# Far rows gathered by ranges of 768 nodes with a shared half slot, and the copies of the sums on one engine

### Which function is being tuned?

```python
h = jnp.maximum(_layernorm(x, axis=-1), 0.0)
messages = h[src] @ W + b
out = segment_sum(messages, dst)
deg = clip(segment_sum(ones, dst), 1.0, None)
result = x + out / deg[:, None]
```

### What was edited?

The far edges are now counted in pairs of windows, 768 nodes, with 3 slots of 128 and half a slot of 64 for each. The two halves of a step share the seventh slot: partitions 0 to 63 for the first pair, 64 to 127 for the second. So a step has 7 gathers and 19 tiles to normalize. Which slot can reach which nodes is bounded by constants, checked in the setup (`TESTS`); an input outside them would take the general path at the kernel's end, as one outside the old bounds did. For a pair the products with hit matrices are 360 and 216 columns wide in the first window, and 264, 384 and 150 in the second, where they were 384 and 216 in each. The DVE writes 7 hit matrices for a step instead of 8; the odd slot's statistics read it twice by a broadcast. All four copies of the sums are in ACT's program. The setup's tables come in 2 blocks of 66 rows instead of 3 of 88, each row with 449 entries instead of 257.

```diff
-SLOTS = 2
+PAIR = 2 * WINDOW
 GROUP = 4
-SKIP = 56
-DVE_COPY = 1
+PAIRS_STEP = GROUP // 2
+FULL = 3
+SHARED = FULL * PAIRS_STEP
+HALF = P // 2
+PACKED = FULL * P + HALF
+
+END0 = 120
+SKIP1 = 56
+END1 = 88
+SKIP3 = 78
+FAR_SLOTS = ((0, 1), (2, SHARED), (3, 4), (5,))
 RING = 3
-TABLE_ROWS = 88
+TABLE_ROWS = 66
...
-    WINDOWS = STEPS * GROUP
-    BLOCKS = WINDOWS // TABLE_ROWS
-    BLOCK_STEPS = TABLE_ROWS // GROUP
-    assert BLOCKS * TABLE_ROWS == WINDOWS and STEPS % RING == 0
-    PACKED = SLOTS * P
-    LIST_ROWS = 126 * 400
+    PAIRS = STEPS * PAIRS_STEP
+    BLOCKS = PAIRS // TABLE_ROWS
+    BLOCK_STEPS = TABLE_ROWS // PAIRS_STEP
+    assert BLOCKS * TABLE_ROWS == PAIRS and STEPS % RING == 0
...
-    GS = GROUP * SLOTS
+    GS = SHARED + 1
     LN = GT + GS
-    LATE = P - SKIP
+    MID0 = TILES * (P - SKIP1)
+    MID1 = TILES * END1
...
-        hit0 = sb("hit0", [P, RING, GROUP, TILES, P])
-        hit1 = sb("hit1", [P, RING, GROUP, TILES, LATE])
+        hit0 = sb("hit0", [P, RING, PAIRS_STEP, TILES, END0])
+        hit1 = sb("hit1", [P, RING, PAIRS_STEP, MID0 + MID1])
+        hit2 = sb("hit2", [P, RING, PAIRS_STEP, TILES, P])
+        hit3 = sb("hit3", [P, RING, TILES, P - SKIP3])
...
                 for k in range(0, GS, 2):
-                    last = dve.bn_stats(stats[:, r, GT + k:GT + k + 2, :].rearrange("p k c -> p (k c)"),
-                                        rows[:, :, k:k + 2])
+                    pair = rows[:, :, k:k + 2] if k + 1 < GS else rows[:, :, k:k + 1].to_broadcast([P, D, 2])
+                    last = dve.bn_stats(stats[:, r, GT + k:GT + k + 2, :].rearrange("p k c -> p (k c)"), pair)
                 return last
...
+            def compare(out, nodes, r, slot):
+                return dve.tensor_scalar(out, nodes, far_n[:, r, slot:slot + 1], None, ALU.is_equal)
+
             def early_hits(r, w):
-                dve.tensor_scalar(hit0[:, r, w], node_no[:, :, :], far_n[:, r, SLOTS * w:SLOTS * w + 1], None,
-                                  ALU.is_equal)
+                a, bank = divmod(w, 2)
+                if bank == 0:
+                    compare(hit0[:, r, a], node0[:, :, :], r, FULL * a)
+                elif a == 0:
+                    compare(hit3[:, r], node3[:, :, :], r, SHARED)
 
             def late_hits(r, w):
-                dve.tensor_scalar(hit1[:, r, w], node_late[:, :, :], far_n[:, r, SLOTS * w + 1:SLOTS * w + 2],
-                                  None, ALU.is_equal).then_inc(hits_ready, 1)
+                a, bank = divmod(w, 2)
+                if bank == 0:
+                    last = compare(hit1[:, r, a], node1[:, :], r, FULL * a + 1)
+                else:
+                    last = compare(hit2[:, r, a], node2[:, :, :], r, FULL * a + 2)
+                last.then_inc(hits_ready, 1)
...
-            def copy_zT(it, r, first):
-                s = it * RING + r
-                dve.wait_ge(z_ready, s * GROUP + DVE_COPY + 1)
-                if not first:
-
-                    dve.wait_ge(m_ready, (s - 1) * GROUP + DVE_COPY + 1)
-                dve.tensor_copy(zT[:, DVE_COPY, :], ps[0:A, DVE_COPY, 0:WINDOW]).then_inc(zT_copied, 1)
...
                         hits(*after, 0)
                     if old:
                         finish(*before, 1)
-                    copy_zT(it, r, first and r == 0)
...
             def copy_zT(s, w, first):
-                if w == DVE_COPY:
-                    return
                 act.wait_ge(z_ready, s * GROUP + w + 1)
...
-                        for t in range(SLOTS):
-                            k = GT + w * SLOTS + t
-                            act.activation(h[:, r, k, 0:D], x_far[:, r, w * SLOTS + t, :], ACT.Relu,
+                        for slot in FAR_SLOTS[w]:
+                            k = GT + slot
+                            act.activation(h[:, r, k, 0:D], x_far[:, r, slot, :], ACT.Relu,
                                            bias=L[:, 2, k:k + 1], scale=L[:, 1, k:k + 1])
...
-                if w == DVE_COPY:
-                    pe.wait_ge(zT_copied, s + 1)
-                else:
-                    pe.wait_ge(zT_ready, s * (GROUP - 1) + w + (w < DVE_COPY))
+                pe.wait_ge(zT_ready, s * GROUP + w + 1)
...
-                pe.matmul(ps[0:A, w, 0:WINDOW], h[:, r, GT + w * SLOTS, :], hit0[:, r, w].rearrange("p t n -> p (t n)"),
-                          start=False, stop=False)
-                pe.matmul(ps[0:A, w, 0:WINDOW].rearrange("p (t n) -> p t n", t=TILES)[:, :, SKIP:],
-                          h[:, r, GT + w * SLOTS + 1, :], hit1[:, r, w],
-                          start=False, stop=True).then_inc(z_ready, 1)
+                a, bank = divmod(w, 2)
+                Z = ps[0:A, w, 0:WINDOW].rearrange("p (t n) -> p t n", t=TILES)
+                k = GT + FULL * a
+                if bank == 0:
+                    pe.matmul(Z[:, :, 0:END0], h[:, r, k, :], hit0[:, r, a], start=False, stop=False)
+                    pe.matmul(Z[:, :, SKIP1:], h[:, r, k + 1, :],
+                              hit1[:, r, a, 0:MID0].rearrange("p (t n) -> p t n", t=TILES),
+                              start=False, stop=True).then_inc(z_ready, 1)
+                else:
+                    mine = slice(a * HALF, (a + 1) * HALF)
+                    pe.matmul(Z[:, :, 0:END1], h[:, r, k + 1, :],
+                              hit1[:, r, a, MID0:].rearrange("p (t n) -> p t n", t=TILES), start=False, stop=False)
+                    pe.matmul(Z[:, :, :], h[:, r, k + 2, :], hit2[:, r, a], start=False, stop=False)
+                    pe.matmul(Z[:, :, SKIP3:], h[mine, r, GT + SHARED, :], hit3[mine, r],
+                              start=False, stop=True).then_inc(z_ready, 1)
```

More of the change, by code:

```diff
@@ L42 @@
 WINDOW = TILES * P
-SLOTS = 2
+PAIR = 2 * WINDOW
 GROUP = 4
-SKIP = 56
-DVE_COPY = 1
+PAIRS_STEP = GROUP // 2
[8 more added lines that the diff above has]
+FAR_SLOTS = ((0, 1), (2, SHARED), (3, 4), (5,))
 RING = 3
-TABLE_ROWS = 88
+TABLE_ROWS = 66
+TESTS = 6
 EDGE_ROWS = 120
@@ L65, in gnn_layer @@
     BACK = STEPS * STEP - N
-    WINDOWS = STEPS * GROUP
-    BLOCKS = WINDOWS // TABLE_ROWS
-    BLOCK_STEPS = TABLE_ROWS // GROUP
-    assert BLOCKS * TABLE_ROWS == WINDOWS and STEPS % RING == 0
-    PACKED = SLOTS * P
-    LIST_ROWS = 126 * 400
+    PAIRS = STEPS * PAIRS_STEP
+    BLOCKS = PAIRS // TABLE_ROWS
+    BLOCK_STEPS = TABLE_ROWS // PAIRS_STEP
+    assert BLOCKS * TABLE_ROWS == PAIRS and STEPS % RING == 0
+    LIST_ROWS = 126 * 401
     assert LIST_ROWS >= FAR + PACKED + 1
     GT = GROUP * TILES
-    GS = GROUP * SLOTS
+    GS = SHARED + 1
     LN = GT + GS
-    LATE = P - SKIP
+    MID0 = TILES * (P - SKIP1)
+    MID1 = TILES * END1
+    FAULTS = 3 + BLOCKS * TESTS
+    TURNS = 2 * (FULL + PAIRS_STEP)
     EDGE_TILES = E // EDGE_ROWS
@@ L93, in gnn_layer @@
         later = sb("later", [P, P])
-        node_no = sb("node_no", [P, TILES, P])
-        node_late = sb("node_late", [P, TILES, LATE])
+        node0 = sb("node0", [P, TILES, END0])
+        node1 = sb("node1", [P, MID0 + MID1])
+        node2 = sb("node2", [P, TILES, P])
+        node3 = sb("node3", [P, TILES, P - SKIP3])
         Waug = sb("Waug", [A, A])
@@ L99, in gnn_layer @@
         dump_row = sb("dump_row", [P, 1])
-        zeros = sb("zeros", [P, 800])
+        zeros = sb("zeros", [P, 802])
         c_pool = sem("c_pool")
@@ L108, in gnn_layer @@
         far_n = sb("far_n", [P, RING, GS])
-        stats = sb("stats", [P, RING, LN, 3])
+        stats = sb("stats", [P, RING, LN + 1, 3])
         ln = sb("ln", [P, RING, 3, LN])
         h = sb("h", [P, RING, LN, A])
-        hit0 = sb("hit0", [P, RING, GROUP, TILES, P])
-        hit1 = sb("hit1", [P, RING, GROUP, TILES, LATE])
+        hit0 = sb("hit0", [P, RING, PAIRS_STEP, TILES, END0])
+        hit1 = sb("hit1", [P, RING, PAIRS_STEP, MID0 + MID1])
+        hit2 = sb("hit2", [P, RING, PAIRS_STEP, TILES, P])
+        hit3 = sb("hit3", [P, RING, TILES, P - SKIP3])
         zT = sb("zT", [A, GROUP, WINDOW])
@@ L129, in gnn_layer @@
         zT_ready = sem("zT_ready")
-        zT_copied = sem("zT_copied")
         m_ready = sem("m_ready")
@@ L169, in gnn_layer @@
         gap = early_sb("gap", [SEG_ROWS, 2, SEGS])
-        faults = early_sb("faults", [P, 10])
+        faults = early_sb("faults", [P, FAULTS + 1])
         signs = early_sb("signs", [TABLE_ROWS, BLOCKS, SEGS * SEG_ROWS], mybir.dt.bfloat16)
@@ L184, in gnn_layer @@
         wedge = early_sb("wedge", [TABLE_ROWS, BLOCKS, 2, PACKED + 1])
-        wtest = early_sb("wtest", [TABLE_ROWS, BLOCKS, 4])
+        wtest = early_sb("wtest", [TABLE_ROWS, BLOCKS, TESTS])
         dst_loaded = sem("dst_loaded")
@@ L389, in _ @@
             pool.tensor_scalar(rev_pos[:, :], rev_pos[:, :], float(1 << SRC_BITS), None, ALU.mult).then_inc(c_pool, 1)
-            link(pool.tensor_scalar(late[:, :], base[:, :], float(WINDOWS - GROUP), float(-BACK), ALU.is_ge, ALU.mult))
```

(89 more changed lines are left out.)

### What did one profiled run look like?

One profiled execution on the slowest core, in us unless ns is written; L12 is line 12 of the kernel. 1 busy time (PEld: TensorE's weight loads), 2 busy tenths in 40 slices (PEclk: granted clock), 3 DMA queues, 4 the chain that ended last, 5 costly groups with the idle time before them and its releaser, 6 DMA issues.

```text
span 764.7 us, 15088 instructions
## 1 busy us (share of the span) xinstructions
PE 583.3 (76%) x3472; PEld 468.1 (61%) x3472; DVE 638.7 (84%) x2693; ACT 587.9 (77%) x1602; POOL 551.8 (72%) x584
## 2 busy tenths in 40 slices
PE   2001389988888888888888888888888888888997
PEld 2000267776666676766667666666667666766775
DVE  7984578898888888988888898888888897988885
ACT  3100478888888889888888888888888887988886
POOL 4377777777777777777777777777777777777760
PEclk9555599999999999999999999999999999999999
DMA  7013145555555655555556555655566555555552
GB/s 220 8 36 97 39 129 161 143 158 147 160 149 162 163 157 149 148 149 148 159 162 162 149 148 159 159 135 162 162 162 156 149 153 162 144 150 162 162 141 79
DMA packets 91548, 108.91 MB, mean 142 GB/s; under 512 B 14261, under 2 KB 81845, under 8 KB 91530
## 3 DMA queue, kind: packets, MB, share of 16 engines
q1 hardware_dynamic: 72630, 79.11, 32.2%
q0 software_dynamic: 18480, 28.41, 19.6%
q10 hardware_dynamic: 420, 1.21, 0.5%
HBM read 67.85 MB, written 40.81 MB: 142 GB/s over the span
## 4 chain that ended last, share of the span: by engine, by line
POOL 64%; issue 21%; DVE 7%; PE 3%; DMA 3%; ACT 1%; POOLq 0%; SPq 0%; DVEq 0%; ACTq 0%
POOL x_far L481 63%; DVE key L594 2%; DVE found L589 2%; DMA x_far<-in_x_dram,src_table 2%; POOL wpairs L468 1%; ACT h L936 1%; PE ps L1000 1%; PE ps L1013 1%; PE ps L998 1%; PE ps L1002 1%; DMA e_next<-in_dst_dram 1%; DVE stats L707 0%; DMA packed<-pairs,rank_i 0%; DVE far L566 0%; ACT h L930 0%
## 5 line engine op out<-in xcount | busy, mean ns | idle before, releaser
L481 POOL DMA_INDIRECT x_far<-in_x_dram,src_table x528 | 510.9, 968 | 160.9 <-issue 159.7
L936 ACT ACTIVATE h<-x_in,ln 128x96 f32<-128x96 f32 x792 | 308.7, 454 | 0.0
L998 PE MATMUL ps<-ident,h 128*97 128x128 f32 x792 | 146.7, 295 | 108.6 <-ACT h L936 107.8
L1013 PEld LDWEIGHTS ps<-Waug,zT 97*128 97x128 f32 x1584 | 222.7, 196 | 5.6
L1000 PE MATMUL ps<-hit,h 128*97 128x384 f32 x528 | 219.8, 499 | 0.0
L930 ACT ACTIVATE h<-x_far,ln 128x96 f32<-128x96 f32 x528 | 215.5, 457 | 5.3 <-DVE ln L743 2.8
L1013 PE MATMUL ps<-Waug,zT 97*128 97x97 f32 x1584 | 218.4, 275 | 0.0
L773 DVE SCALAR_TENSOR_TENSOR y<-ps,recip,x_in 128x96 f32<-128x96 f32 x792 | 189.1, 305 | 0.2
L998 PEld LDWEIGHTS ps<-ident,h 128*97 128x97 f32 x792 | 97.3, 168 | 129.3 <-ACT h L936 85.4
L707 DVE BATCH_NORM_STATS2 stats<-x_far 128x6 f32<-128x192 f32 x264 | 76.0, 350 | 85.2 <-DMA x_far<-in_x_dram,src_table 85.1
L1002 PE MATMUL ps<-hit,h 128*97 128x216 f32 x528 | 143.3, 354 | 0.0
(11 more groups left out here) (109 smaller groups left out, 172.0 us busy)
## 6 DMA issues: line engine op xcount, KB each, us to landing
x_in<-in_x_dram SPq DMA_DIRECT2D x132, 288.0 KB, 3.5
out_dram<-y SPq DMA_DIRECT2D x132, 288.0 KB
x_far<-in_x_dram,src_table POOLq DMA_INDIRECT x528
packed<-zeros ACTq DMA_DIRECT2D x3, 393.8 KB
e_dst<-in_dst_dram SPq DMA_DIRECT2D x1, 525.0 KB, 4.8
e_src<-in_src_dram SPq DMA_DIRECT2D x1, 525.0 KB, 5.6
packed<-pairs,rank_i POOLq DMA_INDIRECT x12, 3.2
wpairs<-packed,start_i POOLq DMA_INDIRECT x9, 3.4
```

Source lines behind the costliest of these rows:

```text
L481: pool.indirect_dma_start(out=x_far[:, r, t, :], out_offset=None, in_=x, in_offset=bass.IndirectOffsetOnAxis(ap=src_table[:, s, t:t + 1], ...
L936: done = act.activation(h[:, r, k, 0:D], x_in[:, r, w, t * D:t * D + D], ACT.Relu, bias=L[:, 2, k:k + 1], scale=L[:, 1, k:k + 1])
L998: pe.matmul(ps[0:A, w, t * P:(t + 1) * P], h[:, r, w * TILES + t, :], ident[:, :], start=(t == 0), stop=False, is_transpose=True)
L1013: last = pe.matmul(ps[:, 4 + w, t * A:(t + 1) * A], zT[:, w, t * P:(t + 1) * P], Waug[:, :], start=True, stop=True)
```

### What were the times without the change?

| | |
|---|---|
| median of 3 runs | 770.16 us |
| profiled execution, its own time | 766.44 us |
| its span in the trace | 764.7 us |
| busy PE / DVE / ACT / POOL | 583.3 / 638.7 / 587.9 / 551.8 us |

### Faster or slower?

New time over old: 0.924, so faster.

The changed kernel takes 710.36 us (median of 4 runs, 708.46 to 711.95) against 768.12 us before: ratio 0.924, with a 95% interval of 0.919 to 0.929. It is 58 us faster.

The account below looks back on a forecast made before the run. POOL was taken to bound the step: seven gathers, 8.9 us, 8.95 with handovers, 1.18 us less. Over about 62 steps that saves 73 us, plus 2 us of setup: 770 - 75 = 695 us, between 684 and 714.

Parts of the forecast that it names:

- POOL still sets the pace: In each step, POOL's gathers stay the limit at 8.95 us, with three engines within 0.7 us of it.
- the 62 counted: About 62 of the 66 steps run at the new pace, saving 73 us; the first ones lie under the low clock.
- The gain is the gather taken away: In each step on POOL, eight gathers take 10.15 us; seven need 8.9 us.
- Seven gathers set the next step at 8.9 us, 8.95 with handovers: On POOL, 7 x 1.277 = 8.9 us a step; handovers make it 8.95 us, 1.18 us less than before.
- Its term for the columns: On PE, a step's products grow from 2400 to 2748 columns, adding 0.6 us to 8.6 us busy.
- ACT and DVE are no limit: In each step, ACT stays near 8.7 us of work and DVE falls from 8.7 to about 8.2 us.
- The setup is 2 us shorter: In the setup, six indirect DMAs for nine, each larger, and a later first table: 2 us less at the end.
- The way to no gain: PE, with 9.2 us of work, waits 1.1 us a step for ACT: 10.3 us, 781 us; chance of slower 0.03.

### Why was the prediction right in the time and wrong in the engine?

The prediction was 695 us, between 684 and 714; the time is 710.36. The direction and the source of the gain held; the step that failed is "POOL still sets the pace". That the time still fell within the range is in part luck, since no term of the sum leads to its upper end. From the forecast gain of 75 us the slower step took 15 (0.24 us in 62 steps), the setup 4.7 (the first gather came 2.7 us later, not 2 us earlier) and the end of the kernel 4.7, and four more steps at the new pace than the 62 counted gave 3.8 back: 54.5 us between the two profiled spans.

**The gain is the gather taken away: right, and shown.** The prediction read the old step as eight gathers of 1.27 us, or 10.15 us; by its own figures eight are 10.2, and the trace has 10.18 us. With an eighth gather put back into the changed kernel the step went to 10.22 us and the time to 772.9 us in one run, the old level. With one gather taken from the old kernel, its far edges left out and nothing else changed, the time fell from 769.2 to 678.2 us. This is the main cause of the measured outcome: a step that had to take 10.18 us no longer has to, and falls to what the next engine needs.

**Seven gathers set the next step at 8.9 us, 8.95 with handovers: wrong for this kernel.** The step is 9.24 us and TensorE sets it, with no idle time between 300 and 500 us and 85% of the chain of waits. TensorE's sum was mis-sized. The prediction had a busy time of 8.6 + 0.6 = 9.2 us for it, above its own 8.95 us for the step, and did not turn it into a sum from start to start. Its term for the columns, 348 more in a step, 0.6 us, holds: the chain has 0.33 + 0.65 + 0.36 + 0.64 = 1.98 us for a window before, 7.92 for four, and 1.93 and 2.32 for the two kinds now, if the half slot's cost is set aside, 8.50 for four. What it left out is that the half slot is multiplied with 64 rows among products of 128 and 97. That product takes 0.42 instead of 0.25 us and the next one 0.84 instead of 0.64 us, since the weights are not loaded during the product before. Twice in a step this is 0.74 us, and 8.50 + 0.74 = 9.24 us, the measured step. With the same product taken over all 128 rows the kernel took 688.7 us at 8.98 us a step, 22 us less, and the gathers lead the chain again, at the pace foretold. The step gives back only 0.26 of the 0.74 us, 17 us in 66 steps, because the gathers then bound it; another 4.2 us come from the shorter time behind the last gather (24.4 instead of 28.6 us).

The page "TensorEngine Tiling (Array Packing)" of the Trainium skill says under "Key Properties" that changing the tiling mode, and not only the tile, drains TensorE. The trace fits this, if the 64-row product is such a change: its weights started to load 0.09 us after the 384 columns had gone through, while weights of 128 rows loaded during the product before them.

**ACT and DVE are no limit: right.** The prediction put ACT at 8.7 and DVE at 8.2 us of work; between 300 and 500 us they were busy 191.5 and 180.5 us, 8.8 and 8.3 us of each 9.24 us step. Where VectorE copied window 1's sums as before, the kernel took 709.8 us: the fourth copy's place has no effect as long as TensorE sets the step. At a shorter step it could matter: in the old kernel with seven gathers, where VectorE has its copy and eight hit matrices, VectorE was busy 198.65 of 200 us at 8.83 us a step and led the chain with 77%, beside the gathers with 8.76 us of their own. The changed kernel with all 128 rows and the copy on VectorE at once was not tried.

**The setup is 2 us shorter: wrong in sign.** With six gathers of lists instead of nine the last one ended at about 66 us, but POOL then stood idle 7.2 us until the first, larger table was there, and the first gather of a step started 2.7 us later than before, at 73.0 us. Another 4.7 us came behind the last gather, where TensorE had work left. The sum had the first with the wrong sign and the second not at all.

**The way to no gain, that TensorE would wait 1.1 us a step for ACT: did not happen.** Its wait ahead of the transposes was 11.3 us in the whole span, 0.2 us a step. The busy time of 9.2 us a step that I drew on for it was close to the real step by luck. The old kernel's 8.6 us was 7.92 us of work, drawn out where the transposes came one by one behind ACT (0.39 to 0.41 us up to the next product around 400 us, where 0.33 us is enough) and where the last product before a wait counted to its end (0.81 instead of 0.64 us). In the new kernel this part is gone, and the time around the 64-row product, which the prediction did not have, stands in its place.

### What carries over to other kernels?

When the resource that sets the pace is relieved, the time falls only to the next engine's own sum, and this sum has to be built from starts to starts of its instructions. A partial product can cost more than its columns: here 64 rows among 128 saved nothing and cost 0.37 us each time, more than the product's own 0.25 us. Where half a tile is enough, give it all rows with zeros in the unused ones, or put such products together, and price that against the extra work (neither was tried here; the run with 128 rows added the other pair's entries too).

### What did the runs show of the hardware that was not expected?

Besides the 64-row product: the mean of a gather is not the same in all kernels, though its median stays at 944 to 945 ns. Over the span it was 967 ns in the changed kernel, 978 with the product of 128 rows, 957 in the old kernel with seven gathers, and 1015 ns where VectorE copied window 1's sums again. With 0.30 us of issue time each, seven gathers so come to 8.8 to 9.2 us.

In two kernels the slow ones stand at a fixed place of the step. In the changed kernel it was the seventh of a step, 1.09 us on average, and the six others took 0.94 to 0.95. With the copy on VectorE it was the sixth, 1.43 us on average and in every step of the steady part. One such gather, and the hit matrix of 480 columns that VectorE was writing towards its end:

```profile
318.52 1.46 POOL L507 DMA_INDIRECT x_far<-in_x_dram,src_table  x1 [0.30 <-issue]
...
319.56 0.64 DVE L769 TENSOR_SCALAR hit<-node,far_n 128x480 f32<-128x480 f32 x1
```

That matrix took 0.64 us, where one of the same size took 0.46 us in the changed kernel, so both were slower at the same time; which held up the other, and by what, was not tried. POOL then had no wait for ACT left, and the step was the same 9.24 us. The 0.49 us by which the sixth gather was longer than the median are about what the changed kernel's POOL spent on its wait for a buffer (0.36 us a step) and its slow seventh gather (0.14 us) together.
